# Latent attention: row maxima of the first two head groups from unstacked parts, with three part buffers

### What does this kernel compute?

```python
q_lat = q @ q2l_w.T + q2l_b            # 16 heads, 32 latent columns each, T = 512 of the core's batch
k_lat = k @ kv2l_w.T + kv2l_b
v_lat = v @ kv2l_w.T + kv2l_b
q_lat = q_lat * cos + _rotate_half(q_lat) * sin
k_lat = k_lat * cos + _rotate_half(k_lat) * sin
q_for_k = q_lat @ wqk_w.T + wqk_b
att = einsum('bhql,bhkl->bhqk', q_for_k, k_lat) * L ** (-0.5)
att = where(causal, att, -inf)
att = softmax(att, axis=-1)
y_lat = einsum('bhqk,bhkl->bhql', att, v_lat)
```

### Which lines change?

Scores for the maxima of the first two groups (those taken alone) are no longer computed from the stacks. `score_alone` reads the parts themselves: the 32 rows of head h, three products (high by high, high by low, low by high) for each score tile, accumulated in the bank of that head. The tile of 128 keys shares its head's bank with the tile of 384, in the same chunk. The other two groups still use the stacks. There are three buffers of parts instead of two, so that only group 3 waits for a buffer to be read out; the buffer in `Z` that parts had is now that of `prob0`. The wait for the previous group's stack ahead of writing parts and of issuing stack DMAs is gone, and the stack semaphores are one for each group. GpSimd sums the rotated keys of all groups (VectorE did for groups 0 and 1), and its frame memsets are spread differently. The ballast products ahead of the first maxima are 6 instead of 22, and 0 instead of 5 ahead of the second.

```diff
--- before.py
+++ after.py
@@ -1052,7 +1052,7 @@
     rope = scratch(1)
     qr, kr = sb("qr", [P, T]), sb("kr", [P, T])
 
-    parts = (sb("parts", [P, 4, T], F32R)[:], scratch(0).bitcast(F32R))
+    parts = [sb(f"parts{i}", [P, 4, T], F32R)[:] for i in range(3)]
     part = [{k: x[:, i, :] for i, k in enumerate(("q_high", "q_low", "k_high", "k_low"))} for x in parts]
     stack_parts = [(x[:, 0:3:2, :], x[:, 0:4:3, :], x[:, 1:3, :]) for x in parts]
     stacks = [sb(f"stack{i}", [ROWS, 2, HG, T], F32R) for i in range(NG)]
@@ -1061,11 +1061,11 @@
     val = sb("val", [P, TT, H1, VW])
     peak, peak_parts = sb("latent_peak", [P, HG, TT]), sb("peak_parts", [P, 2, HG * TT])
     peakT = sb("peak_partsT", [2 * HG * TT, P], F32R)
-    prob = [sb(f"prob{k}", [P, HG, T - k * P]) for k in range(TT)]
+    prob = [scratch(0)] + [sb(f"prob{k}", [P, HG, T - k * P]) for k in range(1, TT)]
     yT = sb("yT", [P, T])
     total = sb("total", [P, TT, HG])
     S = {k: p.sem(f"{name}_{k}") for k in (
-        "framed", "valued", "vT", "v_turned", "projected", "roped", "q_summed", "k_summed", "mixed", "q_high", "q_low", "k_high", "k_low", "stacked", "stacked_by_act",
+        "framed", "valued", "vT", "v_turned", "projected", "roped", "q_summed", "k_summed", "mixed", "q_high", "q_low", "k_high", "k_low", "stacked0", "stacked1", "stacked2", "stacked3",
         "cut", "scored", "maxed", "split", "peak_turned", "peak_taken", "peak_placed", "shifted", "exped", "attended", "y_taken",
         "y_back", "y_done", "v_placed", "split_link", "y_link")}
 
@@ -1079,7 +1079,7 @@
     SCORE, SHIFT, PROJ, MIX, BACK, Y = (0, 1), (2, 3, 4), (5, 6), 2, 6, 7
     last_in = lambda j, banks: max(i for i in range(N) if i % len(banks) == j % len(banks))
 
-    score_banks = lambda attends: SCORE if attends else SCORE_ALONE
+    alone_chunks = [((3, h),) for h in range(HG)] + [((2, h), (0, h)) for h in range(HG)] + [((1, 0),), ((1, 1),), ((1, 2), (1, 3))]
 
     def slots(eng, slot):
 
@@ -1094,34 +1094,32 @@
             eng.wait_ge(S[sem], value)
 
 
-    buffer = lambda g, attends: 0 if attends else g % 2
-
-    def wait_stacked(eng, groups):
-
-        wait(eng, "stacked", 16 * HG * (3 * groups - min(groups, 2)))
-        wait(eng, "stacked_by_act", 16 * HG * min(groups, 2))
+    def wait_stacked(eng, *groups):
+
+        for g in groups:
+            eng.wait_ge(S[f"stacked{g}"], 16 * HG * 3)
 
     has_peak = lambda b, g: not isinstance(b, int) or 0 <= NG * b + g + 1 < NG
 
-    def stack(eng, g, i, done):
+    def stack(eng, g, i):
 
         for h in range(HG):
-            eng.dma_start(stacks[g][L1 * i:L1 * (i + 1), :, h, :].bitcast(F32), stack_parts[g % 2][i][L1 * h:L1 * (h + 1)].bitcast(F32))\
-                .then_inc(S[done], 16)
+            eng.dma_start(stacks[g][L1 * i:L1 * (i + 1), :, h, :].bitcast(F32), stack_parts[g % len(parts)][i][L1 * h:L1 * (h + 1)].bitcast(F32))\
+                .then_inc(S[f"stacked{g}"], 16)
 
     with nc.Block() as block:
         @block.gpsimd
         def _(pool):
             frames = [(ks[i][3 * L1:ROWS, :, :].bitcast(F32), 1.0) for i in range(NG)] + [(val[:], 0.0), (val[:, :, :, HD1:HD1 + 1], 1.0)]
 
-            def frame(g):
-
-                pool.wait_ge(S["k_low"], g + 1)
-                for i in range(2 * g, min(2 * g + 2, len(frames))):
-                    nc.gpsimd.memset(*frames[i]).then_inc(S["framed"], 1)
-                    pool.wait_ge(S["framed"], i + 1)
+            def frame(i):
+
+                nc.gpsimd.memset(*frames[i]).then_inc(S["framed"], 1)
+                pool.wait_ge(S["framed"], i + 1)
 
             nothing = nc.gpsimd.to_reg(0.0)
+            frame(0)
+            frame(1)
 
             def slot(b, g, projects, maximizes, attends):
                 u = NG * b + g
@@ -1145,17 +1143,15 @@
                 if attends:
                     cut(1)
                 if projects:
-                    if maximizes:
-                        wait(pool, "roped", 4 * (u + 4) + 4)
-                        wait(pool, "k_low", u + 4)
-                        nc.gpsimd.tensor_tensor(kr[:, :], rope[:, 2, :], rope[:, 3, :], ALU.add).then_inc(S["k_summed"], 1)
+                    wait(pool, "roped", 4 * (u + 4) + 4)
+                    wait(pool, "k_low", u + 4)
+                    nc.gpsimd.tensor_tensor(kr[:, :], rope[:, 2, :], rope[:, 3, :], ALU.add).then_inc(S["k_summed"], 1)
                     wait(pool, "k_high", u + 5)
-                    own = part[buffer(g, attends)]
-                    wait_stacked(pool, u + 3)
-                    nc.gpsimd.tensor_tensor(own["k_low"], kr[:, :], own["k_high"].bitcast(F32), ALU.subtract)\
+                    nc.gpsimd.tensor_tensor(part[g % len(parts)]["k_low"], kr[:, :], part[g % len(parts)]["k_high"].bitcast(F32), ALU.subtract)\
                         .then_inc(S["k_low"], 1)
                 if not attends:
-                    frame(g)
+                    wait(pool, "k_low", u + 5)
+                    frame(g + 2)
             slots(pool, slot)
 
         @block.sync
@@ -1169,15 +1165,14 @@
                         sp.dma_start(to[3 * L1 + s:3 * L1 + s + 1, :, :].bitcast(F32).rearrange("p h (t q) -> p (h t) q", t=TT),
                                      peakT[s * HG * TT:(s + 1) * HG * TT, :].bitcast(F32)).then_inc(S["peak_placed"], 16)
                 if projects:
-                    wait_stacked(sp, u + 4)
                     wait(sp, "q_high", u + 5)
                     wait(sp, "k_high", u + 5)
-                    stack(sp, g, 0, "stacked")
+                    stack(sp, g, 0)
                     wait(sp, "q_low", u + 5)
-                    stack(sp, g, 2, "stacked")
+                    stack(sp, g, 2)
                     if maximizes:
                         wait(sp, "k_low", u + 5)
-                        stack(sp, g, 1, "stacked")
+                        stack(sp, g, 1)
             slots(sp, slot)
 
         @block.tensor
@@ -1222,16 +1217,35 @@
                     wait(pe, "q_low", u + 4)
                     nc.tensor.matmul(bank[MIX][:, :], p.wqkT[:, :], qr[:, :], start=True, stop=True).then_inc(S["mixed"], 1)
 
+                def score_alone(j):
+
+                    own = part[g - 2]
+                    if j == 0:
+                        p.keep_running(bank[Y], 6 if g == 2 else 0)
+                        for k in ("q_high", "q_low", "k_high", "k_low"):
+                            wait(pe, k, u + 3)
+                    wait(pe, "maxed", N * (u + 3) + (max(j - HG + 1, 0) if j < N - 1 else N - HG + 1))
+                    for t, h in alone_chunks[j]:
+                        o, nk, of_head = bank[SCORE_ALONE[h]], (t + 1) * P, slice(L1 * h, L1 * (h + 1))
+                        first = 3 * P if t == 0 else 0
+                        for m, (of_q, of_k) in enumerate(SPLIT):
+                            nc.tensor.matmul(o[:, first:first + nk], own[f"q_{of_q}"][of_head, t * P:nk], own[f"k_{of_k}"][of_head, 0:nk],
+                                             start=(t > 0 and m == 0), stop=False)
+                    for t, h in alone_chunks[j]:
+                        first = 3 * P if t == 0 else 0
+                        last = nc.tensor.matmul(bank[SCORE_ALONE[h]][:, first + t * P:first + (t + 1) * P], p.ident_b[:, :], p.causal_b[:, :],
+                                                start=False, stop=(t != 2))
+                    last.then_inc(S["scored"], 1)
+
                 def score(j):
 
+                    if not attends:
+                        return score_alone(j)
                     t, heads = max_chunks[j]
-                    banks = score_banks(attends)
-                    i, o, nk = (g + 2) % NG, bank[banks[j % len(banks)]], (t + 1) * P
+                    i, o, nk = (g + 2) % NG, bank[SCORE[j % len(SCORE)]], (t + 1) * P
                     if j == 0:
-                        if not attends and g >= 2:
-                            p.keep_running(bank[Y], 22 if g == 2 else 5)
-                        wait_stacked(pe, u + 3)
-                    wait(pe, "maxed", N * (u + 3) + max(j - len(banks) + 1, 0))
+                        wait_stacked(pe, *((0, 1, 2) if g == 0 else (3,)))
+                    wait(pe, "maxed", N * (u + 3) + max(j - len(SCORE) + 1, 0))
                     for n, h in enumerate(heads):
                         nc.tensor.matmul(o[:, n * nk:(n + 1) * nk], qs[i][0:3 * L1, h, t * P:nk], ks[i][0:3 * L1, h, 0:nk],
                                          start=(n == 0), stop=False)
@@ -1360,14 +1374,14 @@
                         a(peakT[:, :], bank[Y][0:2 * HG * TT, 0:P], ACT.Copy).then_inc(S["peak_taken"], 1)
                     if projects and j == 8:
                         wait(act, "mixed", u + 5)
-                        a(part[buffer(g, attends)]["q_high"], bank[MIX][:, :], ACT.Identity, bias=p.wqk_bias[:, :]).then_inc(S["q_high"], 1)
+                        if g >= len(parts):
+                            wait_stacked(act, g - len(parts))
```

(28 more changed lines are left out.)

### What did one profiled run look like?

One profiled execution on the slowest core, in us unless ns is written; L12 is line 12 of the kernel. 1 busy time (PEld: TensorE's weight loads), 2 busy tenths in 40 slices (PEclk: granted clock), 3 DMA queues, 4 the chain that ended last, 5 costly groups with the idle time before them and its releaser, 6 DMA issues. The chain is left out here.

```text
span 313.1 us, 4791 instructions; the slowest of 8 cores (308.1 to 313.1 us)
## 1 busy us (share of the span) xinstructions
PE 269.4 (86%) x1660; PEld 194.5 (62%) x1660; DVE 221.4 (71%) x621; ACT 119.1 (38%) x223; POOL 74.8 (24%) x95
## 2 busy tenths in 40 slices
PE   8869968999997989999999993889969998978840
PEld 3435956988764568888888871645545564444440
DVE  3987461799996799898989996686995572036660
ACT  1662124534431525435363531120225547715300
POOL 3440025246620930000000000076542111100230
PEclk9999996999999999999999997599999999999995
DMA  6874899400000000000000000066668000000001
GB/s 164 188 253 101 256 278 349 192 1 1 2 0 3 0 0 3 0 0 2 0 0 2 2 2 0 0 166 153 148 142 201 2 4 4 0 1 0 3 0 42
DMA packets 15695, 20.86 MB, mean 67 GB/s; under 512 B 3600, under 2 KB 9888, under 8 KB 15664
## 3 DMA queue, kind: packets, MB, share of 16 engines
q1 hardware_dynamic: 14880, 19.37, 22.4%
q10 hardware_dynamic: 784, 1.11, 1.6%
HBM read 13.86 MB, written 0.26 MB: 45 GB/s over the span
## 5 line engine op out<-in xcount | busy, mean ns | idle before, releaser
L89 PE MATMUL bank<-ballast 128*128 128x512 bf16 x224 | 55.2, 394 | 4.8 <-DVE own_la_latent_peak L1394 1.8
L89 PEld LDWEIGHTS bank<-ballast 128*128 128x128 bf16 x224 | 22.0, 102 | 29.0 <-issue 8.2
L1394 DVE TENSOR_REDUCE own_la_latent_peak<-bank 128x1 f32<-128x512 f32 (+3 forms) x44 | 26.7, 637 | 10.4 <-PE bank L1239 10.0
L880 PE MATMUL bank<-own_w_raw,own_ffn_product 128*128 128x128 f32 x256 | 33.7, 277 | 0.0
L880 PEld LDWEIGHTS bank<-own_w_raw,own_ffn_product 128*128 128x128 f32 x256 | 32.3, 191 | 1.7
L928 ACT ACTIVATE own_ffn_silu<-bank 128x512 f32<-128x512 f32 x32 | 18.8, 599 | 35.0 <-PE bank L851 33.2
L851 PE MATMUL bank<-XT_high,own_w_high 128*128 128x512 f32 x64 | 28.3, 442 | 2.2 <-PEq L160 1.5
L1353 ACT ACTIVATE own_la_prob<-bank 128x512 f32<-128x512 f32 (+1 forms) x44 | 23.0, 559 | 16.5 <-PE bank L1263 11.0
L851 PE MATMUL bank<-XT_high,own_w_low 128*128 128x512 f32 x64 | 25.2, 394 | 0.0
L851 PE MATMUL bank<-XT_low,own_w_high 128*128 128x512 f32 x64 | 25.0, 391 | 0.0
L1155 POOL TENSOR_TENSOR own_la_parts<-own_la_kr,own_la_parts 128x512 fp32r<-128x512 f32 x2 | 2.5, 1270 | 93.0 <-ACT own_la_parts L1366 93.0
(11 more groups left out here) (327 smaller groups left out, 564.3 us busy)
## 6 DMA issues: line engine op xcount, KB each, us to landing
own_w_raw<-in_ffn_w SPq DMA_DIRECT2D x8, 768.0 KB, 13.7
own_la_stack<-own_la_parts SPq DMA_DIRECT2D x20, 128.0 KB, 2.5
own_la_stack<-Z SPq DMA_DIRECT2D x20, 128.0 KB, 2.4
X<-in_x SPq DMA_DIRECT2D x8, 256.0 KB, 6.6
w_wk<-in_wk SPq DMA_DIRECT2D x1, 512.0 KB, 8.6
w_wqT<-in_wqT SPq DMA_DIRECT2D x1, 512.0 KB, 7.2
w_wv<-in_wv SPq DMA_DIRECT2D x1, 512.0 KB, 6.6
w_wo<-in_wo SPq DMA_DIRECT2D x1, 512.0 KB, 6.7
```

The source lines that it names most:

```text
L89: self.nc.tensor.matmul(bank[:, :], self.ballast[:, 0:P], self.ballast[:, :], start=True, stop=True)
L880: last = nc.tensor.matmul(o[:, of_tile], product[n % PRODUCTS][:, of_tile], down[:, e, c, :], start=(c == 0 and t == 0), stop=(c == FC - 1 ...
L1394: v.tensor_reduce(peak[:, heads[0]:heads[0] + n, t], bank[banks[j % len(banks)]][:, 0:n * nk].rearrange("p (h k) -> p h k", h=n), AX, ALU. ...
```

### How fast was the old version?

| | us |
|---|---|
| time, median of 3 runs (range) | 315.2 (315.1 to 315.25) |
| the profiled execution: its own time | 314.63 |
| the profiled execution: span, slowest of 8 cores | 313.1 |
| TensorE busy over the span | 269.4 |
| VectorE busy over the span | 221.4 |
| ScalarE busy over the span | 119.1 |
| GpSimd busy over the span | 74.8 |
| latent attention, first to last matmul stage, about | 196.7 to 262 |

### Faster or slower?

Slower: a run takes 8.7% more time than it did.

The changed kernel took 343.24 us (median; 339.37 to 346.08), the kernel before 315.15 us beside it. The ratio is 1.087, with a 95% interval of 1.081 to 1.093: slower by some 28 us. The forecast was 317.5 us.

A forecast was written before the change was run, and what follows sets the result against it. TensorE, at about 12.9 us per stage, was to replace VectorE as limit: 209.9 - 0.8 + 2 x 12.9 + 0.8 = 235.7 us, last maximum 2.3 us later, attending unchanged; so 317.5 us, range 313.6 to 319.5 us.

The forecast's parts named there:

- The first score: Lead-in: with 6 ballast products and no wait for the stacks, it starts at about 209.9 us, 3.7 us earlier.
- the limit of both stages: Stages of maxima taken alone: TensorE has about 12.9 us of work per stage, above VectorE's some 11 us.
- cost by its columns and not its rows: Score products, first two groups: 10,240 more columns are 4.6 us, five more mask products 0.3 us: 4.9 us per group.
- the prediction's sum: End of second stage: last score near 235.7 us, its maximum at 236.7 to 237 against 234.56 us, 2.3 us later.
- hardly any overlap: Three products of a head: same 32 rows and same bank, so they were expected to hardly overlap; no separate size.
- The rival: Both stages: neighbouring row groups overlap, two VectorE stages of 11.3 us end at 233.3 us; about 314.0 us; faster: chance 0.25.
- The attending stage: After the stages of maxima taken alone: unchanged, so the kernel time moves only by what comes before.
- The third buffer and the key sums on GpSimd: Part buffers and key sums moved to POOL: relieve what no longer bounds; no size given.

### Why was the prediction wrong?

The main cause of the loss: in the two stages in which maxima are taken alone, TensorE spends more than half of its time on products that use 32 of the array's 128 rows, one row group (32 neighbouring rows) at a time, and its granted clock falls from 1.00 to 0.50 (2.4 to 1.2 GHz) and stays there for some 48 us on the slowest core. The two stages grew from 22.4 to 53.2 us. With nothing changed but all 128 rows in each of those products, the clock stayed at 1.00, the stages took 29.4 us, and the kernel took 318.25 us instead of 343.24 (the kernel before had 316.06 us on the same chip as the former, 315.15 us beside the latter).

The 30.8 us can be split by two runs that have the changed kernel's order of instructions, each read on a core whose clock stayed at 1.00:

| kernel | 512-column products | clock in the stretch | both stages |
|---|---|---|---|
| before, 16 products of 96 rows a group | one, up to its mask: 0.24 to 0.35 us | 1.00 | 22.4 us |
| 48 products of 128 rows | three: 0.77 us in the mean | 1.00 | 29.4 us |
| 48 products of 64 rows, core 2 | three: 0.89 us in the mean | 1.00 | 34.0 us |
| the changed kernel, 48 products of 32 rows | three: 0.90, then 1.58 us | 0.55 | 53.2 us |

So the added products and columns cost 7.0 us (29.4 - 22.4), the wider spacing (the longer first product of a head and the longer way to its mask) 4.6 us (34.0 - 29.4), and the clock 19.2 us (53.2 - 34.0). With 64 rows, six other cores kept the clock through the score products but ran the ballast behind them at the low one; they took 35.2 to 35.5 us. Against the three costs stand 3.6 us that the earlier start gives.

Point by point:

- The first score was to start 3.7 us earlier, because it no longer waits for the stacks. Right: from the first projection to the first score it took 13.4 us instead of 17.0, 3.6 us less.
- TensorE was to become the limit of both stages in place of VectorE. Right: TensorE is busy for 52.12 of the 53.20 us, and with the clock held (128 rows) still for 27.89 of 29.40 us, VectorE for 24.03.
- A product was to cost by its columns and not its rows, which made 4.9 us more for each group. This is the step that failed. The columns alone came near it: with 128 rows the two stages grew by 7.0 us, where the prediction's sum had 6.0 us of growth (2.3 later plus 3.7 earlier). That kernel took 2.2 us more than the kernel before, where 2.3 had been forecast; as its stages grew by 1.0 us more than the sum had, some of that closeness is luck. Part of the 1.0 us is likely in the narrow products, as an estimate: four products of 128 columns take 0.50 us from their first start to the mask (220.33 to 220.83 us before; the 0.66 us that the prediction read contains the way of the last one through the array), which is more than twice their price by columns. But rows count twice over. They changed the spacing at each change between few rows and all rows: of three products of 512 columns the third starts 0.23 us after the second with 32 rows as with 128, but the first takes 0.34 us and the way to the full-row mask 0.32 us (with 128 rows 0.22 to 0.31 us, but for the very first head, and 0.24 us). And they changed the clock, which no term of the sum had; the prediction took the granted clock of 1.00 in the stages of before as a constant, though the change replaced the very products during which it was read.
- Between the three products of a head there was to be hardly any overlap. Right: 0.90 us for three. The Trainium skill ("TensorE: Matmul & The Clock Gate", Part 3, The mechanism, under What overlaps and what doesn't) says that a weight load runs behind a product in flight only if its row group is another one, and also names a background weight buffer as a way. The trace shows more overlap than the row groups alone would allow: within a head all three products use the same 32 rows, and the third starts 0.23 us after the second, its weights loaded while the second still runs, just as with all 128 rows. No run here shows by which way they go. The same page's summary table (Why this matters for your kernels) calls a single 32-row product as long as a full one. The trace agrees for a product behind another of its form (0.23 us either way).
- The rival was that neighbouring row groups overlap and the kernel gets to 314.0 us. In the changed kernel nothing of it happens, since the neighbours of a product are of its own row group. With the four heads in turn the overlap is there (twelve products in 0.91 us), and the kernel still took 320.77 us: on a core at full clock the two stages lasted 27.9 us, because TensorE and VectorE wait for each other at blocks of four banks, and on the seven other cores 29.2 to 31.1 us, with the clock low for part of them. So the rival's sum was wrong too: it took VectorE's 11.3 us for a stage without any such wait.
- The attending stage was to be unchanged. Right: 36.8 against 36.7 us.
- The third buffer and the key sums on GpSimd were to relieve what no longer bounds. Right: with the scores taken from the stacks again, and their ballast with them, the kernel took 315.6 us, level with before (ratio 0.994 to 1.003).

What other causes were put to the test: the ballast taken out (22 to 6 products, and 5 to 0) is not the cause, for with it put back the clock fell 5.5 us after the first 32-row product on the slowest core and the kernel took 346.89 us; on four of eight cores the clock came back for 3.5 to 6.8 us around the second ballast, and fell again. The array standing still between products is not the cause by itself, for with 64-row products at the same spacing (0.89 us for three) the clock held through the score products on seven of eight cores. And it is not the form of a 32-row product: with two heads of neighbouring row groups in turn, each product issued twice so that TensorE stayed busy (30.09 of 31.60 us), the clock stayed at 1.00 on all cores and the kernel took 319.98 us. What is left is how many of the array's rows work at one time: with 32 all eight cores fell, with 64 one of eight at the same spacing and none in the pairs, with 128 none.

Open: why with 64 rows one core fell and seven did not. Between the cores the program is the same, and the traces give no reason. Open too is whether the wider spacing has a share in the fall: the pairs and the 128 rows, with no fall at all, were also spaced a little closer.

### What carries over to other kernels?

A product of few rows is no shorter than one of many and can cost the clock besides. When an engine's busy share near 100% is part of an argument, ask how much of the array is at work in it. Heads or blocks on different row groups should take turns product by product, not one after the other (in this kernel that saved most of the loss but gained nothing over the kernel before: 320.77 and 319.98 us); and a pre-computation that saves a wait by small products is to be priced by a look at the granted clock of the very stretch it fills.

### What was not expected of the hardware?

- The granted clock fell to 0.50 in a stretch in which TensorE was recorded busy for every microsecond (16.00 of 16.00 us from 209 to 225 us on the slowest core, at a mean clock of 0.72), and stayed low for some 48 us.
- Twelve 32-row products in four row groups take 0.91 us, as three in one do (0.90 us): 4.0 times as fast as four runs of three. The Trainium skill ("TensorE: Matmul & The Clock Gate", Part 3, Measured speedup vs the span model) has 3.07 times for four row tiles; here it was more.
- Three 32-row products of 512 columns and the way to the mask take 1.58 us at the low clock and 0.90 us at the high one.
- 64-row products, two row groups each, leave the clock at 1.00 for as long as they run on seven cores and at a mean of 0.65 over the two stages on one, in one and the same execution.
- A change between 32-row and full-row products costs time at full clock: the first 32-row product of a head takes 0.34 us and the way to the full-row mask 0.32 us, where 32-row products behind each other start 0.23 us apart.
